# Weight-group sums of a ternary feed-forward layer: four 32-column matmuls and a spreading matmul in place of four full ones

**Profiler page.** The page is one execution under the profiler, slowest core; times in us unless marked ns, Lnnn a source line. Parts: engine busy times, 40 slices in busy tenths (PEclk is TensorE's granted clock), DMA queues, the critical chain, the costliest instruction groups (busy, mean ns, idle before and its releaser), DMA issues.

```text
span 2827.7 us, 35942 instructions; the slowest of 8 cores (2807.4 to 2827.7 us)
## 1 busy us (share of the span) xinstructions
PE 2610.9 (92%) x11968; PEld 1106.1 (39%) x11968; DVE 1580.2 (56%) x2026; ACT 1580.1 (56%) x1388; POOL 163.8 (6%) x324
## 2 busy tenths in 40 slices
PE   3887789899899888798999999999999999999999
PEld 2333333333332222343444444444444444444444
DVE  5465564644231111247766666666666667667665
ACT  1112454567879998333665656666565655444442
POOL 1010000000000000100000000000000000000000
PEclk8898899999999999898999999999999999999999
DMA  9263123411001000991444444344444344555552
GB/s 220 72 104 95 54 68 53 97 38 53 1 1 30 1 1 1 225 213 35 71 68 68 67 68 66 65 65 67 68 68 67 64 81 96 100 100 98 114 97 53
DMA packets 58447, 209.90 MB, mean 74 GB/s; under 512 B 6816, under 2 KB 6944, under 8 KB 54048
## 3 DMA queue, kind: packets, MB, share of 16 engines
q0 software_dynamic: 36720, 135.28, 29.3%
q1 hardware_dynamic: 21552, 72.34, 7.6%
HBM read 326.08 MB, written 16.78 MB: 121 GB/s over the span
## 4 chain that ended last, share of the span: by engine, by line
PE 79%; DVE 6%; issue 5%; ACT 5%; DMA 4%; POOL 0%; ACTq 0%; DVEq 0%; SPq 0%; POOLq 0%
PE pq L610 31%; PE pq L636 16%; ACT pr L682 3%; PE pq L505 3%; PE pf4t L523 3%; PE pf4t L556 3%; PE pf5t L556 3%; PE pq L578 3%; PE pf5t L526 3%; PE pf6t L471 2%; DMA wob<-wo 2%; PE pf7t L485 2%; PE pf6t L485 2%; PE pq L499 2%; PE pf6t L479 2%
## 5 line engine op out<-in xcount | busy, mean ns | idle before, releaser
L610 PE MATMUL pq<-ln2x,aw 128*128 128x512 bf16 x4096 | 922.7, 381 | 11.6 <-DVE ln2x L913 11.6
L610 PEld LDWEIGHTS pq<-ln2x,aw 128*128 128x128 bf16 x4096 | 401.5, 98 | 501.6 <-issue 22.2
L716 ACT ACTIVATE aw<-raw 128x2048 bf16<-128x2048 bf16 x192 | 366.2, 1907 | 380.0 <-PE pq L636 227.5
L636 PE MATMUL pq<-hn,aw 128*128 128x512 bf16 x2048 | 452.5, 379 | 0.0
L718 ACT ACTIVATE raw<-raw 128x2048 bf16<-128x2048 bf16 x192 | 366.8, 1910 | 18.1 <-ACT aw L716 0.7
L689 ACT ACTIVATE u<-pq 128x1024 f32<-128x1024 f32 x288 | 295.1, 1026 | 114.9 <-PE pq L505 96.5
L682 ACT ACTIVATE pr<-u 128x1024 bf16<-128x1024 f32 x288 | 302.6, 1053 | 0.0
L636 PEld LDWEIGHTS pq<-hn,aw 128*128 128x128 bf16 x2048 | 200.3, 98 | 241.7
L799 DVE TENSOR_TENSOR aw<-aw,raw 128x2048 bf16<-128x2048 bf16 x192 | 235.3, 1225 | 34.2 <-DVE aw L795 34.2
L792 DVE TENSOR_TENSOR aw<-aw,wth 128x2048 bf16<-128x2048 bf16 x192 | 235.3, 1225 | 33.2 <-DVE wth L785 33.2
L523 PE MATMUL pf4t<-pr,vtm 128*128 128x512 bf16 x576 | 177.5, 390 | 75.5 <-DVE pr L858 40.6
(11 more groups left out here) (99 smaller groups left out, 2110.9 us busy)
## 6 DMA issues: line engine op xcount, KB each, us to landing
raw<-wt POOLq DMA_DIRECT2D x192, 512.0 KB, 5.1
xt<-x_all SPq DMA_DIRECT2D x32, 1024.0 KB, 5.4
wqh<-wq POOLq DMA_DIRECT2D x32, 512.0 KB, 5.4
wob<-wo POOLq DMA_DIRECT2D x26, 512.0 KB, 16.4
x<-x_ofm SPq DMA_DIRECT2D x4, 2048.0 KB, 41.3
x1s<-x SPq DMA_DIRECT2D x32, 256.0 KB, 9.7
x1l<-x1s SPq DMA_DIRECT2D x16, 512.0 KB, 5.8
out_fm<-obuf SPq DMA_DIRECT2D x32, 256.0 KB, 5.2
```

Source lines behind the costliest of these rows:

```text
L610: m = e.matmul(pf(P, g % 4), chunk(P, blk, c), own(P, "ln2x", c, tc), start=(c == 0), stop=(c == DC - 1))
L636: m = e.matmul(pf(P, 2 * (db % 2) + tc), chunk(P, k, c), own(P, "hn", hc, tc), start=(hc == 0), stop=(hc == NH2 - 1))
L716: e.activation(out=b[f"aw{k % 4}"][:], in_=b[f"raw{k % 4}"][:], func=AF.Abs).then_inc(s["wabs"], 1)
```

**Starting point.**

| quantity | before |
|---|---|
| median of 3 runs | 2828.2 us (2825.41 to 2829.55) |
| profiled execution | 2829.26 us, span of its slowest core 2827.7 us |
| PE busy over the span | 2610.9 us (92%) |
| DVE and ACT busy | 1580.2 and 1580.1 us (56% each) |
| POOL busy | 163.8 us (6%) |
| chain that ended last, PE's share | 79%, of it L610 31% and L636 16% |
| the reduction after a block's sums (L779) | about 0.69 us each |

**Task.**

```python
x = x + attention(layernorm(x))           # x: 2 x 4096 x 2048, 16 heads, 4 key groups, causal
x = x + ffn(layernorm(x))

def ternary_quant(w):                      # groups of 64 weights
    w = w.astype(bfloat16); w_g = w.reshape(-1, 64)
    scale = clip(mean(abs(w_g), -1), 1e-8, None)
    q = clip(round(w_g / scale), -1, 1)
    return q * scale
def ffn(x):                                # gate and up 16384 x 2048, projection 2048 x 8192
    gate, up = split(x @ ternary_quant(w_gate_up).T)
    return rms_norm(silu(gate) * up) @ ternary_quant(w_proj).T
```

**Modification.** For blocks from the fifth on, `blk4` is replaced by `blk32`, which has 32 columns and gives each sum once. Four matmuls, one for each 512 columns of the block, write to the four 32-partition quarters of one PSUM bank. VectorE reduces that bank from 512 to 128 columns. GpSimd splits the f32 result into three bf16 parts whose sum it is. A block later, three accumulating matmuls of 128 columns with the constant `spread` add the four quarters and the three parts and repeat each sum on its 4 partitions. VectorE reads the scales from PSUM. VectorE's order in the stage changes, and two constants are loaded after the layer norm.

```diff
+            blk32=np.kron(np.eye(32), np.ones((4, 1))).astype(BF),
+            spread=np.tile(np.kron(np.eye(32), np.ones((1, 4))), (4, 1)).astype(BF),
...
+    def slice_sum(k):
+        e.wait_ge(s["wabs"], k + 1)
+        if k == 4:
+            e.wait_ge(s["s2small"], 2)
+            e.wait_ge(s["sumc"], 32)
+        else:
+            e.wait_ge(s["wpart"], k)
+        for i in range(4):
+            m = e.matmul(P.p4[32 * i:32 * i + 32, :], b["blk32_sb"][:], b[f"aw{k % 4}"][:, i * 512:(i + 1) * 512],
+                         start=True, stop=True)
+        m.then_inc(s["wsl"], 1)
+    def spread_sum(k):
+        e.wait_ge(s["wsplit"], 4 * (k - 4) + 4)
...
+        for c in range(3):
+            m = e.matmul(P.p5[:, k % 2 * 128:k % 2 * 128 + 128], b["spread_sb"][:], b[f"wsp{k % 2}"][:, c * 128:(c + 1) * 128],
+                         start=(c == 0), stop=(c == 2))
+        m.then_inc(s["wtot"], 1)
...
-            if c == (12 if blk < 4 else 4) and tc == 1 and blk >= 1:
-                block_sum(blk + 3)
+            if tc == 1:
+                if c == (6 if blk >= 4 else 13) and blk >= 2:
+                    spread_sum(blk + 2)
+                if c == (1 if blk >= 4 else 11) and blk >= 1:
+                    slice_sum(blk + 3)
...
-            if c == 10 and k + 3 < NBLK:
-                block_sum(k + 3)
+            if c == 8 and k + 3 < NBLK:
+                slice_sum(k + 3)
+            if c == 11 and k + 2 < NBLK:
+                spread_sum(k + 2)
...
+    def quarter_sums(k):                       # VectorE
+        e.wait_ge(s["wsl"], k - 3)
...
+        e.reduce_sum(b[f"wpart{k % 2}"][:].unsqueeze(2), P.p4[:].rearrange("p (c j) -> p j c", c=4), axis=AX.X
+                     ).then_inc(s["wpart"], 1)
...
+    quarter_sums(4)
     for k in range(4, NBLK + 4):
...
+        if k + 1 < NBLK:
+            quarter_sums(k + 1)
+        if k < NBLK:
+            group_scales(k)
+            ternary(k)
...
+    def split_sums(k):                         # GpSimd, after load_block(k + 2)
...
+        e.tensor_scalar(sp[:, 0:128], part[:], 1.0, None, ALU.mult).then_inc(s["wsplit"], 1)
+        e.tensor_tensor(res[:], part[:], sp[:, 0:128], ALU.subtract).then_inc(s["wsplit"], 1)
+        e.tensor_scalar(sp[:, 128:256], res[:], 1.0, None, ALU.mult).then_inc(s["wsplit"], 1)
+        e.tensor_tensor(sp[:, 256:384], res[:], sp[:, 128:256], ALU.subtract).then_inc(s["wsplit"], 1)
...
+    e.wait_ge(s["ln2"], 4 * DC)                # SyncE
+    for n_ in ("blk32", "spread"):
+        e.dma_start(out=b[n_ + "_sb"][:], in_=ap[n_]).then_inc(s["sumc"], 16)
```

More of the change, by code:

```diff
@@ L231, in host_inputs @@
             blk4=np.kron(np.eye(32, dtype=np.float32), np.ones((4, 4), dtype=np.float32)).astype(BF),
+            blk32=np.kron(np.eye(32, dtype=np.float32), np.ones((4, 1), dtype=np.float32)).astype(BF),
+            spread=np.tile(np.kron(np.eye(32, dtype=np.float32), np.ones((1, 4), dtype=np.float32)), (4, 1)).astype(BF),
             x_ofm=np.ascontiguousarray(
@@ L250 @@
         "wo0 wo1 wo2 wo3 wo4 wo5 xin0 xin1 xin2 xin3 womm wores x1copy x1sq x1stat s2small s2rs ln2 x1store "
-        "raw0 raw1 raw2 raw3 wpart wtot wsc wabs wsgn wmask wmul wq grp gate up sq sqmm "
+        "raw0 raw1 raw2 raw3 sumc wsl wsplit wpart wtot wsc wabs wsgn wmask wmul wq grp gate up sq sqmm "
         "r2small r2ln r2rs x1ld0 x1ld1 oscale oadd out0 out1").split()
@@ L273, in build @@
         ("ident", [128, 128], BF16, EI), ("ones_sq", [128, 128], BF16, EI), ("blk4", [128, 128], BF16, EI),
+        ("blk32", [128, 32], BF16, EI), ("spread", [128, 128], BF16, EI),
         ("biask", [128, 1024], BF16, EI), ("biasq", [128, H * 128], BF16, EI), ("causal", [128, 512], BF16, EI),
@@ L366, in build @@
     o = at(o, "hn", [128, NH2 * OWN], BF16)
+    for i in (0, 1):
+        o = at(o, f"wsp{i}", [128, 384], BF16)
+    o = at(o, "wres", [128, 128], F32)
+    o = at(o, "blk32_sb", [128, 32], BF16)
+    o = at(o, "spread_sb", [128, 128], BF16)
     o = at(9 * KB, "rbc", [128, OWN], F32)
@@ L558, in block_sum @@
         m.then_inc(s["wtot"], 1)
+    def slice_sum(k):
[11 more added lines that the diff above has]
+        e.wait_ge(s["wsplit"], 4 * (k - 4) + 4)
+        if k == 4:
+            e.wait_ge(s["s2small"], 2)
+        if k >= 5:
+            e.wait_ge(s["wsc"], 2 * (k - 1) + 1)
+        for c in range(3):
+            m = e.matmul(P.p5[:, k % 2 * 128:k % 2 * 128 + 128], b["spread_sb"][:], b[f"wsp{k % 2}"][:, c * 128:(c + 1) * 128],
+                         start=(c == 0), stop=(c == 2))
+        m.then_inc(s["wtot"], 1)
     def ln2_stat(n):
@@ L778, in group_scales @@
         e.wait_ge(s["wtot"], k + 1)
[L779 to L782, removed]
+        if k < 4:
+            total = b[f"wpart{k % 2}"][:]
+            e.reduce_sum(total.unsqueeze(2), sum_bank(P, k).rearrange("p (c j) -> p j c", c=4), axis=AX.X
+                         ).then_inc(s["wpart"], 1)
+            e.wait_ge(s["wpart"], k + 1)
+        else:
+            total = P.p5[:, k % 2 * 128:k % 2 * 128 + 128]
+        e.tensor_scalar(b[f"wsc{k % 4}"][:], total, 1.0 / 64, SCALE_MIN, ALU.mult, ALU.max
                         ).then_inc(s["wsc"], 1)
@@ L785, in group_scales @@
         e.tensor_scalar(b[f"wth{k % 4}"][:], b[f"wsc{k % 4}"][:], 0.5, None, ALU.mult).then_inc(s["wsc"], 1)
+    def quarter_sums(k):
+        e.wait_ge(s["wsl"], k - 3)
+        if k >= 6:
+            e.wait_ge(s["wsplit"], 4 * (k - 6) + 4)
+        e.reduce_sum(b[f"wpart{k % 2}"][:].unsqueeze(2), P.p4[:].rearrange("p (c j) -> p j c", c=4), axis=AX.X
+                     ).then_inc(s["wpart"], 1)
     def ternary(k):
@@ L948, in dve_program @@
     gated(1, 1)
+    quarter_sums(4)
     for k in range(4, NBLK + 4):
[L950 to L953, removed]
+        if k == 6:
             gated(3, 1)
@@ L1048, in pool_program @@
             load_block({12: 4, 14: 5, 17: 6, 20: 7}[n])
-    for k in range(8, NBLK):
-        load_block(k)
+    def split_sums(k):
+        n = 4 * (k - 4)
+        part, res, sp = b[f"wpart{k % 2}"], b["wres"], b[f"wsp{k % 2}"]
+        e.wait_ge(s["wpart"], k + 1)
+        if n:
+            e.wait_ge(s["wsplit"], n)
+        if k >= 6:
+            e.wait_ge(s["wtot"], k - 1)
+        e.tensor_scalar(sp[:, 0:128], part[:], 1.0, None, ALU.mult).then_inc(s["wsplit"], 1)
+        e.wait_ge(s["wsplit"], n + 1)
+        e.tensor_tensor(res[:], part[:], sp[:, 0:128], ALU.subtract).then_inc(s["wsplit"], 1)
+        e.wait_ge(s["wsplit"], n + 2)
+        e.tensor_scalar(sp[:, 128:256], res[:], 1.0, None, ALU.mult).then_inc(s["wsplit"], 1)
+        e.wait_ge(s["wsplit"], n + 3)
+        e.tensor_tensor(sp[:, 256:384], res[:], sp[:, 128:256], ALU.subtract).then_inc(s["wsplit"], 1)
+    split_sums(4)
+    split_sums(5)
+    for k in range(8, NBLK + 2):
+        if k < NBLK:
+            load_block(k)
+        split_sums(k - 2)
 def sp_program(e, P):
```

**Effect.** Run time went down by 1.4%.

The changed kernel took 2787.8 us in the median of its four executions, against 2828.88 us for the kernel before on the same chip: 41.1 us less. In one of the four executions of each kernel the cores of one die ran at a lower granted clock; such executions count in these two medians alone, and without them the medians are 2786.39 and 2828.2 us. The ratio is 0.9856, 95% interval 0.984 to 0.9873.

A forecast was written before the change was run, and what follows sets the result against it. TensorE was taken to bound the feed-forward stages; 0.70 us replacing 0.86 us in 188 blocks gains 30 us, and the entry may cost 2 us, so from 2,828.88 us it predicted 2,800 us, range 2,772 to 2,832.

The forecast's parts named there:

- TensorE bounds the feed-forward stages: Two feed-forward matmul stages, from about 1,360 us: TensorE busy in all 200 us shown, so each spared matmul shortens the run.
- strips run side by side: Each block's sums: four 32-column strip matmuls overlap and cost 0.42 us, about 0.2 of it the switch there and back.
- pairs of 32-row products in attention: Attention before the change: two 32-row products, seemingly side by side, take 901.66 to 902.08, 0.42 us, the strips' price.
- the 0.45 us taken: Each block's four strip matmuls: 0.42 us plus a little for four weight loads.
- three spreading matmuls cost 0.25 us: Each block's three 128-column matmuls with new weights: 0.25 us, beside the strips' 0.45 us.
- eight transposes in 0.61 us: Eight 128-column transposes span 0.61 us, ends included, under 0.08 us each; basis for the spreading's price.
- the longer chain and the later VectorE work are free: Reduction, four GpSimd operations and spreading have nearly a 6.9 us block to pass through; earlier sums keep over a microsecond.
- 2 us were allowed for the entry: Entry to the stage: the new chain and the late constants may cost 2 us.
- 30 us in the blocks: The 188 blocks: 0.70 us replaces 0.86 us, 0.16 us gained each, 30 us in all.

**Why the prediction was right, and where its terms were off.**

The main cause: four matmuls that each fill a 32-column strip of the array run side by side. The four sums of a block cost TensorE 0.43 us instead of 0.86 us. With the same sums done by full-width matmuls and all else of the change kept, the kernel took 2862.33 to 2866.46 us instead of 2785.85 to 2789.22 us, and its stage from the first sums to the end 1542.8 us instead of 1463.4 us; with the strips in two pairs, full-width matmuls between them, it took 2868.22 us.

- That TensorE bounds the feed-forward stages, so that every spared matmul shortens the run: right. It stays busy for 200.00 of 200 us at a clock of 1.00 before and after, and the stage from the first sums to the end fell from 1501.7 to 1463.4 us.
- That strips run side by side, argued from the pairs of 32-row products in attention that cost 0.42 us with the switch: right, 0.43 us against the 0.45 us taken. The argument was weaker than its outcome: 0.42 us for a pair is also what two streamings of 0.215 us one after the other cost, with no switch. That two strips (0.44 us) and four (0.43 us) cost the same decides it: one streaming of 0.215 us and 0.21 us more for going in and out.
- The Trainium skill ("TensorE: Matmul & The Clock Gate", section "Measured speedup vs the span model") gives 2.38 times for three 32-column matmuls of 512 columns that are packed, with some 4 ns for each further one. Four strips here lie in 0.40 us by the trace, so the overlap agrees; in the middle of full-width products the gain is only 0.86 to 0.43 us, 2 times.
- The Trainium skill ("TensorEngine Tiling (Array Packing)", section "Key Properties") says that changing the tiling mode drains TensorE, without a price. The 0.21 us that each excursion pays beside its streaming, paid twice when the strips go in pairs, agrees with that.
- That three spreading matmuls cost 0.25 us: too dear. They cost 0.17 us, 0.06 us each. The price came from eight transposes in 0.61 us with the modelled end included, divided by eight; the distance between starts is what counts in a dense sequence. This is the mis-sized term: 0.25 - 0.17 = 0.08 us times 188 is 15 us, and with the 0.02 us on the strips the block gains 0.26 us instead of 0.16, 48 to 49 us instead of 30.
- That the longer chain and the later VectorE work are free: right in the steady blocks, where TensorE waits for none of them. At the entry to the stage it waits 1.3 us, where 2 us were allowed for the entry.
- What was not seen: the order of work at the start of the last projection. The prediction looked for slack in a steady block alone. VectorE's place in its list now lies a block later against TensorE, and the mean square, fixed at a place in that list, came later too. ScalarE waits for it before it makes the next block's absolute values. TensorE stood idle for 5.84 us once, and the granted clock was 0.66 in the 10 us around the restart, so that 8.7 us were lost. With the mean square one place earlier the wait was gone and the stage 8.7 us shorter.

The sum with measured terms: 188 times 0.26 us is 48.9 us; less 1.3 us at the entry and 8.7 us at the wait, 38.9 us. The stage became 38.3 us shorter. The profiled executions are 40.0 us apart on their slowest cores; the other 1.7 us lie ahead of the stage, where the cores of one execution differ by more than that (the first sums started between 1305.7 and 1326.0 us on the eight cores before), and are not explained by the runs. The prediction had 30 us in the blocks less 2 us at the entry, 28 us. That it came as near as it did is in part luck: the blocks gained 19 us more than forecast, and the wait that was not seen took 8.7 us of that back.

**What to carry to other kernels.**

Where TensorE bounds a stage and a product needs few output rows, give each piece its own 32-partition strip and issue all four strips together: the price here is one streaming of 0.215 us and one excursion of 0.21 us, so splitting the four into two pairs lost all that they gained. Read the cost of a short matmul from the distance between starts in a dense sequence, not from spans that hold a modelled end. When an engine's list is shifted by a block against the others, go through every one-off item that is pinned to a place in that list; steady blocks can have slack while one such item stops the whole pipeline.

**What the runs showed of the hardware.**

- GpSimd's and VectorE's operations took longer where they ran side by side, although each works on its own data. The last GpSimd step of the split (128x128, two f32 inputs) takes 0.43 us where VectorE does no quantizing pass beside it (2337.97 us in the changed kernel, where VectorE reads the scales from PSUM) and 0.98 us in the median. VectorE's threshold (128x128) takes 0.195 us before and 0.464 us in the median after; in the changed kernel, too, it took 0.195 us wherever no GpSimd operation ran beside it (seven of 192 times). Its first quantizing pass takes 1.23 us before and 1.30 us after. In the steady blocks this cost nothing, since TensorE waited for neither engine. That the engines share something is inferred from these durations, not tested by a run.

```profile
2325.52 0.20 DVE L785 TENSOR_SCALAR wth<-wsc 128x128 bf16<-128x128 bf16 x1
2325.89 1.23 DVE L792 TENSOR_TENSOR aw<-aw,wth 128x2048 bf16<-128x2048 bf16 x1 [0.17 <-DVE wth L785]
```

These are the threshold and the first pass before: start and us.

```profile
L1117 POOL TENSOR_TENSOR wsp<-wres,wsp x188: 425/977/1250, 1329.3 to 2761.1; 128x128 bf16<-128x128 f32 x188
```

```profile
L827 DVE TENSOR_SCALAR wth<-wsc x192: 195/464/465, 1169.9 to 2767.6; 128x128 bf16<-128x128 bf16 x192
```

These are the last step of the split and the threshold in the changed kernel: minimum, median and maximum in ns, then the first and last start.

- A single wait of 5.84 us in a stage that ran at 2.4 GHz cost 2.9 us more behind it: from 2334.0 to 2340.0 us the granted clock was 0.50, which is 1.2 GHz, and six products spanned 2.74 us instead of 1.47 us.
